# Expert lists made in five groups, the later four inside the first experts

## The edit

The lists are made in groups of 2, 4, 4, 4 and 2 experts. Group 0 is made before expert 0; groups 1 to 4 are made inside experts 0 to 3. A group's matmuls hold several experts side by side in the columns, so for each of the 64 tiles there is one matmul instead of one per expert, and the off-diagonal blocks of the result are not used. The digits are stored tile by tile (experts innermost), and the one-hot tables have the expert and the digit innermost. The multiplication by the tile number leaves GpSimd for VectorE. The shares go into a table of their own and are gathered by four further indirect DMAs per expert. In the bisection, the value for the next bit is formed by one instruction behind the count and one more after the result. The one-hot tables share memory with the router's buffers.

```diff
+    GROUPS = ((0, 2), (2, 6), (6, 10), (10, 14), (14, 16))
...
+        def group_of(k):
+            return k + 1 if k is not None and 0 <= k and k + 1 < NG else None
...
@@ sync
+            def list_round(g):
+                a, b = GROUPS[g]
+                eng.wait_ge(list_read, g + 1)
+                eng.dma_start(list_tab[a:b].rearrange("e (l h) -> (e l) h", l=LO), lists[0:LO * (b - a), g]).then_inc(list_stored, 16)
+                eng.wait_ge(list_stored, 16 * g + 16)
+                eng.dma_start(slots[:, a:b], list_tab[a:b].rearrange("e (p s) -> p e s", p=P)).then_inc(slots_in[g], 16)
+
             def stages(at, k):
+                if group_of(k) is not None:
+                    list_round(group_of(k))
...
+            list_round(0)
             eng.wait_ge(shares_ready, 1)
-            eng.dma_start(rows_tab.rearrange("(t p) d -> p t d", p=P)[:, :, D:RW],
+            eng.dma_start(share_tab.rearrange("(t p) e -> p t e", p=P),
...
@@ gpsimd, behind the gather of the rows
+                    if k == -2:
+                        wait_alone(eng, shares_stored, 16, pool_passed)
+                    for s in range(SLOTS):
+                        eng.indirect_dma_start(
+                            out=row_shares[:, c.parity, s], out_offset=None, in_=share_tab,
+                            in_offset=bass.IndirectOffsetOnAxis(ap=gather_at[:, c.parity, s:s + 1], axis=0),
+                        ).then_inc(shares_in[c.parity], 16)
...
@@ scalar
                         eng.activation(hid[:, j], ring[:, j % RING], ACT.Gelu, bias=b1[:, at.parity, j:j + 1]).then_inc(hid_ready, 1)
+                        g = group_of(k)
+                        if g is not None and 2 <= j < 2 + members(g):
+                            row_values(g, j - 2)
...
@@ tensor
+            def listed(g, bank):
+                n = members(g)
+                eng.wait_ge(hot_lo_ready, g + 1)
+                eng.wait_ge(row_values_ready, GROUPS[g][1])
+                eng.wait_ge(tile_values_ready, g + 1)
                 for t in range(NT):
-                    mm = eng.matmul(ps_y[0:LO, c.parity, 0:2 * HI], hot_lo[:, c.parity, :, t],
-                                    values[:, c.parity, :, :, t].rearrange("p v h -> p (v h)"),
+                    mm = eng.matmul(ring[0:LO * n, bank, 0:DIG * n], hot_lo[:, t, 0:n].rearrange("p e l -> p (e l)"),
+                                    values[:, t, 0:n].rearrange("p e v h -> p (e v h)"),
...
-            eng.wait_ge(list_read, E)
+            listed(0, RING - 1)
+            eng.wait_ge(list_read, 1)
...
                         mm.then_inc(y_done, 1)
+                        if s == 1 and group_of(k) is not None:
+                            listed(group_of(k), 0)
+                if group_of(k) is not None:
+                    eng.wait_ge(list_read, group_of(k) + 1)
...
@@ vector
+                if b is not None:
+                    eng.tensor_scalar(bits[:, 1:2], bits[:, 3:4], (3 << b) >> 1, None, ALU.bitwise_xor)
...
-                if b:
-                    eng.tensor_scalar(bits[:, 1:2], bits[:, 0:1], 1 << (b - 1), None, ALU.bitwise_or)
                 got = total(signed[:, :], bits[:, 3:4].bitcast(F32), ALU.is_ge, b)
                 link(eng.tensor_scalar(bits[:, 2:3], got, sign[:, 1:2], None, ALU.is_ge))
-                if b:
-                    eng.scalar_tensor_tensor(bits[:, 3:4], bits[:, 2:3], b, bits[:, 1:2],
-                                             ALU.logical_shift_left, ALU.bitwise_or)
-                link(eng.scalar_tensor_tensor(bits[:, 0:1], bits[:, 2:3], b, bits[:, 0:1],
+                link(eng.scalar_tensor_tensor(bits[:, 3:4], bits[:, 2:3], b, bits[:, 1:2],
...
+            eng.tensor_copy(hi_b[:, :, :], digit_i[:, 1])
+            link(eng.tensor_copy(lo_b[:, :, :], digit_i[:, 0]))
...
+            def hot_stage(g):
+                a, b = GROUPS[g]
+                n = b - a
+                if g:
+                    eng.wait_ge(list_done, g)
+                eng.tensor_tensor(hot_hi[:, :, 0:n], iota_lo[:, 0:HI].unsqueeze(1).unsqueeze(1).broadcast_to([P, NT, n, HI]),
+                                  hi_b[:, :, a:b].unsqueeze(3).broadcast_to([P, NT, n, HI]), ALU.is_equal).then_inc(hot_hi_ready, 1)
+                eng.tensor_tensor(hot_lo[:, :, 0:n], iota_lo[:, :].unsqueeze(1).unsqueeze(1).broadcast_to([P, NT, n, LO]),
+                                  lo_b[:, :, a:b].unsqueeze(3).broadcast_to([P, NT, n, LO]), ALU.is_equal).then_inc(hot_lo_ready, 1)
+                eng.wait_ge(hot_hi_ready, g + 1)
+                eng.tensor_tensor(values[:, :, 0:n, 1], hot_hi[:, :, 0:n],
+                                  tile_no[:, :].unsqueeze(2).unsqueeze(2).broadcast_to([P, NT, n, HI]), ALU.mult).then_inc(tile_values_ready, 1)
...
             def stages(at, k):
+                if group_of(k) is not None:
+                    hot_stage(group_of(k))
```

More of the change, by code:

```diff
@@ L519, in _, with experts_block @@
             pipeline(eng, stages)
-def experts_block(nc, tag, x_tab, rows_tab, list_tab, w):
+def experts_block(nc, tag, x_tab, rows_tab, share_tab, list_tab, w):
     NT = T // P
@@ L534, in experts_block @@
     LO, HI = 32, CAP // 32
+    DIG = 2 * HI
+    GROUPS = ((0, 2), (2, 6), (6, 10), (10, 14), (14, 16))
+    NG, MAXG = len(GROUPS), 4
+    HEAD = 4
     SLOTS = CAP // P
-    RW = D + E
     x_chunks = x_tab.rearrange("(c t p) d -> c p t d", p=P, t=TB)
@@ L549, in experts_block @@
         ident = sb("ident", [P, P])
-        xt = sb("xt", [P, 2, TB, D])
-        xn = sb("xn", [P, 2, TB, D])
         stats = sb("stats", [P, TB, 6])
@@ L558, in experts_block @@
         hscale = sb("hscale", [P, TB])
-        xcols = sb("xcols", [P, 2, KD, CH])
         w_router = sb("w_router", [P, KD, E])
@@ L569, in experts_block @@
         signed = sb("signed", [P, SPAN])
-        flags = sb("flags", [P, SPAN])
         above = sb("above", [P, SPAN])
@@ L582, in experts_block @@
         row_n = sb("row_n", [P, 1])
-        iota_i = sb("iota_i", [P, LO, NT], U32)
+        iota_i = sb("iota_i", [P, LO], U32)
         row_i = sb("row_i", [P, 3], U32)
@@ L590, in experts_block @@
         bits = sb("bits", [P, 4], U32)
[L592 to L595, removed]
+        slot_i = sb("slot_i", [P, NT, E], mybir.dt.int32)
+        digit_i = sb("digit_i", [P, 2, NT, E], mybir.dt.int32)
+        lo_b = sb("lo_b", [P, NT, E], BF16)
+        hi_b = sb("hi_b", [P, NT, E], BF16)
         taken = sb("taken", [P, NQ, NJ, E])
@@ L598, in experts_block @@
         shares = sb("shares", [P, NJ, NQ, E])
-        iota_lo = sb("iota_lo", [P, LO, NT], BF16)
-        iota_hi = sb("iota_hi", [P, HI, NT], BF16)
+        iota_lo = sb("iota_lo", [P, LO], BF16)
         tile_no = sb("tile_no", [P, NT], BF16)
[L602 to L606, removed]
+        values = sb("values", [P, NT, MAXG, 2, HI], BF16)
+        part_sum = sb("part_sum", [P, MAXG * DIG])
+        lists = sb("lists", [P, NG, HI], U32)
         slots = sb("slots", [P, E, SLOTS], U32)
@@ L614, in experts_block @@
         scatter_at = sb("scatter_at", [P, 2, SLOTS], U32)
-        rows = sb("rows", [P, 2, SLOTS, RW])
+        rows = sb("rows", [P, 2, SLOTS, D])
+        row_shares = sb("row_shares", [P, 2, SLOTS, E])
         share = sb("share", [P, 2, SLOTS])
@@ L620, in experts_block @@
         ye = sb("ye", [P, 2, SLOTS, D])
+        with ExitStack() as routing:
+            xt = routing.enter_context(nc.sbuf_tensor(tag + "xt", [P, 2, TB, D], F32))
+            xn = routing.enter_context(nc.sbuf_tensor(tag + "xn", [P, 2, TB, D], F32))
+            xcols = routing.enter_context(nc.sbuf_tensor(tag + "xcols", [P, 2, KD, CH], F32))
+        hot_lo = sb("hot_lo", [P, NT, MAXG, LO], BF16)
+        hot_hi = sb("hot_hi", [P, NT, MAXG, HI], BF16)
         RING = 4
@@ L637, in experts_block @@
         hot_hi_ready, hot_lo_ready, list_done, list_read = sem("hot_hi_ready"), sem("hot_lo_ready"), sem("list_done"), sem("list_read")
-        row_values_ready, tile_values_ready = sem("row_values_ready"), [sem("tile_values_ready0"), sem("tile_values_ready1")]
-        list_stored, slots_in = sem("list_stored"), sem("slots_in")
+        row_values_ready, tile_values_ready = sem("row_values_ready"), sem("tile_values_ready")
+        list_stored, slots_in = sem("list_stored"), [sem(f"slots_in{g}") for g in range(NG)]
         w_in = [sem("w_in0"), sem("w_in1")]
@@ L642, in experts_block @@
         gathered, scattered = [sem("gathered0"), sem("gathered1")], sem("scattered")
+        shares_in = [sem("shares_in0"), sem("shares_in1")]
         etr_done, etr_read, share_ready = sem("etr_done"), sem("etr_read"), sem("share_ready")
@@ L650, in experts @@
         def experts(eng, stages, first=-2):
-            for k in range(first, 2):
+            for k in range(first, HEAD):
                 stages(Place(k // 2, k % 2), k)
-            with eng.Fori(1, E // 2 - 1) as i:
+            with eng.Fori(HEAD // 2, E // 2 - 1) as i:
                 stages(Place(i, 0), None)
```

(121 more changed lines are left out.)

## The program it belongs to

```python
xn = x / sqrt(mean(x * x) + 1e-5) * norm_weight
logits = xn @ router_weight.T + router_bias
probs = softmax(logits)
_, idx = top_k(logits.T, 512)                  # each expert picks its 512 tokens
xe = xn[idx]
h = gelu(einsum('ecd,efd->ecf', xe, fc1_weight) + fc1_bias[:, None, :])
y = einsum('ecf,edf->ecd', h, fc2_weight) + fc2_bias[:, None, :]
gates = take_along_axis(probs.T, idx, axis=1)
output = zeros.at[idx].add(y * gates)          # divided by the sum of a token's gates
x = x + output
```

## The kernel as it stood

| what | value |
|---|---|
| median of three runs | 4242.51 us |
| profiled execution, its own time | 4243.13 us |
| span of the profiled execution | 4241.4 us |
| mean granted TensorE clock | 0.879 |
| PE busy | 3634.0 us (86%) |
| DVE busy | 2669.9 us (63%) |
| ACT busy | 1905.8 us (45%) |
| POOL busy | 2195.5 us (52%) |

### Its profile

One profiled execution on the slowest core, in us unless ns is written; L12 is line 12 of the kernel. 1 busy time (PEld: TensorE's weight loads), 2 busy tenths in 40 slices (PEclk: granted clock), 3 DMA queues, 4 the chain that ended last, 5 costly groups with the idle time before them and its releaser, 6 DMA issues. The chain is left out here.

```text
span 4241.4 us, 47648 instructions
## 1 busy us (share of the span) xinstructions
PE 3634.0 (86%) x16090; PEld 2384.1 (56%) x16090; DVE 2669.9 (63%) x4154; ACT 1905.8 (45%) x2906; POOL 2195.5 (52%) x1158
## 2 busy tenths in 40 slices
PE   6999999872999977888988888888888868189999
PEld 3555555572766653555555555555555557176666
DVE  5555555378311115889999999999998977841111
ACT  3333333120221115777777777777777742021221
POOL 1111111101334323999999999999999970043332
PEclk8999999855799987889898999999998875569999
DMA  1111100150244441000000000000000006024443
GB/s 63 30 30 38 36 30 20 55 171 6 50 123 125 103 107 63 6 15 16 5 11 15 16 16 16 16 15 16 15 16 11 11 16 200 1 53 101 120 124 67
DMA packets 195571, 206.55 MB, mean 49 GB/s; under 512 B 37824, under 2 KB 182080, under 8 KB 195408
## 3 DMA queue, kind: packets, MB, share of 16 engines
q1 hardware_dynamic: 170832, 169.87, 13.0%
q0 software_dynamic: 24576, 34.62, 4.5%
HBM read 153.01 MB, written 51.45 MB: 48 GB/s over the span
## 5 line engine op out<-in xcount | busy, mean ns | idle before, releaser
L1427 POOL TENSOR_TENSOR b_hc<-b_du,b_b_all 128x1024 f32<-128x1024 f32 x512 | 1199.5, 2372 | 116.5 <-PE b_ps_y L1740 102.5
L1572 ACT ACTIVATE b_ps_a<-b_delta,b_a_log 128x512 f32<-128x512 f32 x1024 | 687.8, 690 | 255.3 <-DVE b_hc L1846 251.0
L1740 PEld LDWEIGHTS b_ps_y<-b_ident,b_hc 128*128 128x128 f32 x4096 | 547.1, 157 | 198.7 <-issue 88.7
L1846 DVE TENSOR_TENSOR_SCAN b_hc<-b_ps_a,b_carry,b_hc 128x512 f32<-128x512 f32 x512 | 625.6, 1272 | 47.6 <-ACT b_ps_a L1572 28.2
L1740 PE MATMUL b_ps_y<-b_ident,b_hc 128*128 128x128 f32 x4096 | 616.7, 300 | 33.3 <-POOL b_hc L1437 33.3
L1846 DVE TENSOR_TENSOR_SCAN b_hc<-b_ps_a,b_hc 128x512 f32<-128x512 f32 x512 | 608.0, 1216 | 48.5 <-ACT b_ps_a L1572 27.3
L1861 DVE TENSOR_TENSOR b_hc<-b_hc,b_ps_c 128x1024 f32<-128x1024 f32 x352 | 423.6, 1203 | 52.1 <-PE b_ps_c L1747 51.0
L1437 POOL TENSOR_TENSOR b_hc<-b_hc,b_c_some 128x1024 f32<-128x1024 f32 x160 | 379.3, 2371 | 7.2 <-DVE b_carry L1852 3.7
L231 POOL TENSOR_TENSOR a_sq<-a_hs 128x1024 f32<-128x1024 f32 x16 | 31.0, 1935 | 675.3 <-DVE a_hs L506 675.3
L370 PE MATMUL a_ring<-a_h,a_w_mlp 128*128 128x512 f32 x768 | 344.5, 597 | 5.7 <-DVE a_h L477 5.7
L1646 PE MATMUL b_side<-b_xin,b_diag_conv 128*128 128x512 f32 x512 | 243.7, 599 | 4.5 <-ACT b_xin L1469 2.1
(11 more groups left out here) (387 smaller groups left out, 5958.5 us busy)
## 6 DMA issues: line engine op xcount, KB each, us to landing
f_w<-in_f_w SPq DMA_DIRECT2D x32, 1024.0 KB, 7.9
g_w<-in_f_w SPq DMA_DIRECT2D x32, 1024.0 KB, 7.7
b_xr<-x SPq DMA_DIRECT2D x17, 512.0 KB, 4.4
a_xt<-in_x SPq DMA_DIRECT2D x16, 512.0 KB, 4.0
a_xr<-in_x SPq DMA_DIRECT2D x16, 512.0 KB, 4.6
x<-a_yt SPq DMA_DIRECT2D x16, 512.0 KB, 3.2
f_xt<-x SPq DMA_DIRECT2D x16, 512.0 KB, 4.5
rows_tab<-f_xn SPq DMA_DIRECT2D x16, 512.0 KB, 3.2
```

The costliest lines, as they stand in the source:

```text
L1427: eng.tensor_tensor(hc[:, u % RING], du[:, Hu % 2, 2 * i:2 * i + 2], b_all[:, n].unsqueeze(1).broadcast_to([P, 2, CH]), ALU.mult).then_inc ...
L1572: eng.activation(ps_a[:, q % BANKS], delta[:, H % 2, 2 * i + j], ACT.Exp, scale=a_log[:, 2 * i + j, n:n + 1]).then_inc(a_ready, 1)
L1740: mm = eng.matmul(ps_y[:, t, j * P:j * P + P], hc[:, m % RING, j, t * P:t * P + P], ident[:, :], start=False, stop=m % NS == NS - 1, is_tr ...
L1846: eng.tensor_tensor_scan(h, ps_a[:, (2 * m + j) % BANKS], h, first, ALU.mult, ALU.add).then_inc(scanned, 1)
```

## A guess before measuring

Before expert 0, list making was taken to hold up TensorE; inside the experts TensorE itself bounds. Per block 50 + 11 - 20 = 41 us, 82 us for both, hence 4160 us, range 4130 to 4190 us.

## Timing with the edit

New time over old: 0.9831, so faster.

| | before | after |
|---|---|---|
| median | 4243.36 us (4 runs, 4239.73 to 4248.79) | 4172.07 us (4 runs, 4169.94 to 4175.11) |
| profiled execution, its own time | 4243.13 us | 4175.11 us |
| span of the profiled execution | 4241.4 us | 4173.3 us |
| mean granted TensorE clock | 0.879 | 0.889 |
| PE / DVE / POOL busy | 3634.0 / 2669.9 / 2195.5 us | 3555.9 / 2709.0 / 2356.4 us |

The kernel became faster: the ratio is 0.9831, with a 95% interval of 0.9817 to 0.9845, or 71 us less. VectorE and GpSimd are busy for longer than before, so the gain is one of order, not of less work on those engines. TensorE's busy time fell by 78.1 us, most of it in the list matmuls (59.6 to 17.0 us in the second block); that this alone is not the gain is shown by the first experiment, where it fell as well (to 3560.8 us) and the kernel became slower.

A forecast was written before the change was run, and what follows sets the result against it.

The forecast's parts named there:

- 50 us are saved: Between known slots and expert 0's turning: 82.9 us of list making shrinks to some 33 us, saving 50 us per block.
- About 10 us per block: Bisection of 30 rounds: two short VectorE instructions, 0.153 and 0.159 us plus gaps, leave the chain, saving about 10 us per block.
- The dropped passes: Passes dropped with the bisection's change: 1 to 2 us more saved per block.
- 14 to 24 us per block: Inside the experts: the four later groups take TensorE 4 to 7 us per group of four, costing 14 to 24 us per block.
- VectorE's group passes and the additional gathers should fit beside an expert's 27 us of matmuls: Inside the experts: VectorE's group passes, about 17 us at worst, and the added gathers fit beside 27 us of matmuls.
- At about 4255 us: Strongest opposing case: first four experts wait 20 us each, clock drops in list matmuls, gain used up; slower was given 0.02.

The follow-up runs named there:

- the first experiment: The changed kernel with list groups 1 to 4 put back in front of expert 0, all else kept: 4277.2 us, ratio 1.0085 to the kernel before.

## Review

### Why the prediction was right, and where its terms were off

The forecast was 4160 us with 4130 to 4190 as its range, and the measured median is 4172.07 us. The direction and the main mechanism held. That the sum came so near is partly luck: its terms missed by 3 to 5 us per block in both directions.

The main cause of the gain is that expert 0 no longer waits for 16 lists but for two: from the first digit instruction to expert 0's turning (the transposing of its gathered rows, its first work on TensorE) went 82.90 us before and 28.31 us after in the second experts block, and 82.89 and 28.55 in the first. With the later four groups put back in front of expert 0, and all else of the change kept, the kernel took 4277.2 us, 105 us more than with the change and 35 us more than without any of it. Making lists in groups brings nothing by itself in the layout used here; moving them into stretches where TensorE has an expert's matmuls to do brings all of it and more.

Term by term, for the second block (the spans differ by 68.1 us over both blocks, 33.6 in this one; forecast were 41 per block):

- *"50 us are saved" before expert 0, where only the list of two experts stays*: 54.6 measured. The digits and casts took 2.66 us, the one-hot passes 8.75, at the slow end of what was allowed for; the way from the stored list to the index copy took 3.5 us instead of 4.5, and the gathers 8.0 as forecast. The list matmuls were mis-sized: 7 us forecast, 3.59 measured. The sum assumed that a matmul of twice the columns takes twice as long, but one of 64 columns took 56 ns (3.59 us / 64), where one of 32 took 58 (7.45 us / 128) at the same granted clock of 0.50.
- *"About 10 us per block" from two short VectorE instructions that leave the bisection's chain*: 3.6 measured in the rounds. The step took each instruction's own duration, 0.15 to 0.16 us, and a gap for its price. In the trace of before, the next instruction starts 0.07 us after the start of one that nobody waits for: 3611.29 and 3611.36, 3611.55 and 3611.62. Twice 0.07 us would be 4.2 us in 30 rounds. A round without other work indeed went from 2.15 to 2.02 us; the few that also hold a pass of the softmax gained less. The dropped passes gave 2.1 us (1.4 ahead of the bisection, 0.7 behind its rounds), where 1 to 2 were forecast.
- *"14 to 24 us per block" come back as list matmuls*: these delay TensorE by 12.9 us, less than the least that was forecast.
- *"VectorE's group passes and the additional gathers should fit beside an expert's 27 us of matmuls"*: this step failed, at a price of 10.5 us in the second block and 12.5 in the first. By the sum of the busy times they do fit. But a gather instruction of GpSimd that begins during one of these VectorE passes does not end before that pass does: 4.66 and 8.30 us instead of 0.95. The rows of experts 1 and 2 came too late, TensorE idled 2.85 and 2.87 us (5.71 and 3.00 in the first block), and then ran at 1.2 GHz for some microseconds. With the passes cut into pieces of 1024 columns, so that GpSimd could get in between, all four waits vanished, 9.9 and 13.0 us came back, and the kernel took 4155.17 us, 16.9 less. That shows the cause; the added share gathers, which kept their place in that run, were not enough for it. With 32-bit instead of 16-bit inputs the passes held the gathers up as before (4.36 and 8.29 us), and the kernel took 4169.78 us.
- *Not forecast*: 3.1 us at the end of the block. From the last scatter instruction to the end of the span went 8.0 us before (4233.38 to 4241.4) and 11.1 after (4162.15 to 4173.3). At the end of the first block GpSimd's gap to the next block likewise grew, from 6.42 to 9.51 us. It stood at 11.0 to 11.2 us as well with the later groups put back in front, with the passes in pieces and with 32-bit digits, so neither the place of the groups nor the length of the passes is the reason. The cause was not tried and stays open.
- *"At about 4255 us", if the first four experts wait 20 us each and the clock drops*: this sum does not add up, since four waits of 20 us in two blocks are 160 us and lead from 4160 to 4320. Two of the four experts did wait, for their rows, and by 2.85 to 5.71 us.

So the errors went both ways, in the second block: 4.6 us better in front, 5.3 worse in the bisection with its dropped passes (11 forecast, 5.7 measured), 3.6 worse inside the experts, 3.1 at the end; 7.4 per block together.

### What to carry to other kernels

Work that prepares many units but is needed by one unit at a time should be made only as far as the first unit needs it; the rest goes into the units before its use, even where it then runs on the engine that bounds them: 54.6 us in front were bought for 12.9 us of list matmuls inside, or 23.6 with the waits, which could be taken out. When VectorE work is moved beside GpSimd's indirect DMAs, look not at the sum of the busy times but at the longest single pass, and cut it into pieces: the pieces cost 0.5 us more per 8192 columns here and made the kernel 15 to 17 us faster. A short instruction's price on a chain is the distance between starts, not its duration (0.07 us here, against 0.15).

### What the runs showed of the hardware

- An indirect DMA instruction of GpSimd that begins during a VectorE pass with two inputs in SBUF ends 0.80 to 0.85 us after the pass does, whether the pass takes 4.42 or 8.68 us, and with bf16 or 32-bit inputs alike; alone it takes 0.95 us. Four gathers that began during passes whose one tensor input lies in PSUM (0.75 us each) took 0.95 to 0.96 us and were not held. Even GpSimd's copy of 128x4 indices, 0.19 us alone, took 15.32 us with the four later groups in front, where the passes followed each other closely; it ended 0.05 us after the last of them. The Trainium skill, page "SBUF — State Buffer", section "Who interferes with whom", says that VectorE and GpSimd share a pair of ports which is held for a whole instruction while the other blocks; the lengths above agree. The Trainium skill also says there that a VectorE instruction with two SBUF inputs stands only against GpSimd instructions that read SBUF, and that a probe saw such an instruction not stall a DMA; here such a pass did stall the gather, by 3.7 and 7.4 us, and the measurement decides for a gather, which reads its indices from SBUF; which kind of DMA the probe used, that page of the Trainium skill does not say. Whether the gather is stopped while it reads its indices or while it makes its descriptors no run here shows.
- A comparison of 16-bit operands whose second input is broadcast along the innermost columns took 2.29 us for 2048 columns; with the broadcast on an outer dimension it took 1.21 us. With 32-bit inputs the first took 2.29 us as well.
- A list matmul took 56 ns with 64 columns and 58 ns with 32, both at a granted clock of 0.50.
